# Gate and up projections of a mixture of experts: unscaled tokens stationary instead of scaled tokens moving

### What is the reference?

```python
def _moe_linear(x, router_w, expert_w):      # x [T, din], expert_w [E, dout, din], top K = 2 of E = 8
    logits = x @ router_w.T
    vals, idx = jax.lax.top_k(logits, K)
    probs = jax.nn.softmax(vals, axis=-1)
    combine = jnp.einsum('tk,tke->te', probs, jax.nn.one_hot(idx, n_exp))
    for e in range(n_exp):
        out = out + combine[:, e:e + 1] * (x @ expert_w[e].T)
    return out
g = _moe_linear(xt, router_gate, w_gate)     # 256 -> 1024
u = _moe_linear(xt, router_up, w_up)         # 256 -> 1024
d = _moe_linear(jax.nn.silu(g) * u, router_down, w_down)   # 1024 -> 256
```

### What was edited?

Gate and up now have the unscaled tokens stationary (normed, transposed and split once for each tile: xmh, xml) and 512 weight columns moving. Each of the 128 pieces (16 weights, 4 tiles, 2 halves of 1024) is six matmuls into one of four banks; VectorE multiplies it by the coefficient and adds it into acc in SBUF (ScalarE writes some first pieces). The gate half of acc goes through Silu on ScalarE; the product of gate and up is transposed by TensorE in eight jobs of four float32 blocks, and split. Six pieces stand in the last attention group, and MID_START goes from 6 to 3. The router of the down projection has the intermediate stationary. The ring of split weights goes from four to eight.

```diff
-MID_START = 6
+MID_START = 3
...
-SPLIT_AT = {(G - 1, 8): 0, (G - 1, 11): 1}
-X_AT = {(G - 1, k): i for i, k in enumerate((2, 4, 6, 9, 12))}
...
-W_RING = 4
+SPLIT_AT = {(G - 1, 6): 0, (G - 1, 9): 1}
+PIECES_AT = {(G - 1, k): k - 7 for k in range(7, KT)}
...
+UNITS = [(0, 0), (1, 0)] + [(0, e) for e in range(1, E)] + [(1, e) for e in range(1, E)]
+GATES_DONE = UNITS.index((0, E - 1)) + 1
+AHEAD = 6
+PIECES = [(w, t, h) for w in range(AHEAD) for t in range(TT - 1) for h in range(2)] + \
+        [(w, TT - 1, h) for w in range(AHEAD) for h in range(2)] + \
+        [(w, t, h) for w in range(AHEAD, 2 * E) for t in range(TT) for h in range(2)]
+W_RING = 8
+W_EARLY = 5
+HF = FI // 2
...
+CHAIN = [("out", 2), ("s_norm", 0), ("s_turn", 1), ("s_u", 1), ("s_0", 1), ("s_1", 1), ("s_2", 1), ("s_3", 1), ("s_4", 1),
+         ("s_5", 1), ("s_y", 2), ("g_stats", 1), ("g_norm", 1), ("g_parts", 1), ("g_clean", 1), ("m_stats", 1),
+         ("m_norm", 0), ("m_turn", 1), ("r_logits", 2), ("r_pick", 0)]
+CHAIN_SPLITS = {"s_norm": 2, "s_2": 3, "s_5": 4, "m_norm": 5, "r_pick": 6}
+CHAIN_HIGHS = {"out": 2, "s_0": 3, "s_3": 4, "s_y": 5, "m_turn": 6}
+TAIL = [("v", len(PIECES_AT) - 1), ("g", len(PIECES_AT))]
+def add_part(lag=1):
+    q = sum(item[0] == "g" for item in TAIL) + len(PIECES_AT)
+    TAIL.append(("g", q))
+    if q - lag > max(item[1] for item in TAIL if item[0] == "v"):
+        TAIL.append(("v", q - lag))
+    return q
+for name, n in CHAIN:
+    TAIL.append((name, TT - 1))
+    if name in CHAIN_HIGHS:
+        TAIL.append(("h", CHAIN_HIGHS[name]))
+    if name in CHAIN_SPLITS:
+        TAIL.append(("l", CHAIN_SPLITS[name]))
+    for _ in range(n):
+        add_part()
+catch_up = AHEAD * 2 * (TT - 1)
+while True:
+    q = add_part()
+    w, t, h = PIECES[q]
+    if q == catch_up + 3:
+        TAIL += [("h", 7), ("l", 7)]
+    if q == catch_up + 2 * AHEAD - 1:
+        TAIL += [("h", 8), ("l", 8)]
+    if w >= AHEAD and (t, h) == (1, 1):
+        TAIL += [("h", w + 3), ("l", w + 3)]
+    n = q - (len(PIECES) - 8 * (2 * E - GATES_DONE)) - 4
+    if n >= 0 and n % 6 == 0 and n // 6 < 2 * TT:
+        TAIL.append(("silu", n // 6))
+    if q == len(PIECES) - 2 * TT - 1:
+        break
+for j in range(2 * TT):
+    q = len(PIECES) - 2 * TT + j
+    TAIL += [("g", q)] + ([("v", q - 1)] if j == 0 else [])
+    TAIL += [("v", q), ("i", j)]
+    if j >= 3:
+        TAIL.append(("turn", j - 3))
+    if j >= 3:
+        TAIL.append(("low", j - 3))
+    if j == 3:
+        TAIL += [("h", 18), ("l", 18)]
+DOWN = [(0, 0), "5", (0, 1), "6", (1, 0), "7", (1, 1), (0, 2), (0, 3), (1, 2), (1, 3)] + \
+       [(e, t) for e in range(2, E) for t in range(TT)]
+LAST_TURNS = (5, 6, 7)
...
@@ build
-            xm = sb(s, "xm", [P, TT, D])
+            xmh = sb(s, "xmh", [P, KC, T], F16)
+            xml = sb(s, "xml", [P, KC, T], F16)
...
+            acc = sb(s, "acc", [P, 2, TT, FI])
...
@@ gpsimd
-            def scale_tokens(i):
-                r, e, t0, t1 = X[i]
-                if i == 0:
-                    pool.wait_ge(sem("k_mm"), K_UNITS * B)
-                    pool.wait_ge(sem("v_mm"), V_UNITS * B)
-                pool.wait_ge(sem("cmb_done"), t1)
-                need(pool, "xcT_mm", i - 1)
-                for t in range(t0, t1):
-                    ins = nc.gpsimd.tensor_scalar(xg[:, i % 2, t - t0, :], xm[:, t, :], cmb[:, TT * r + t, e:e + 1], None,
-                                                  ALU.mult)
-                ins.then_inc(sem(f"xg_ready{i % 2}"), 1)
...
@@ tensor
-            def transpose_tokens(i):
-                r, e, t0, t1 = X[i]
-                if i == 0:
+            def part(q):
+                w, t, h = PIECES[q]
+                if q == 0:
+                    pe.wait_ge(sem("v_done"), V_UNITS * G)
                     pe.wait_ge(sem("max_done"), 2 * NP * G)
-                    pe.wait_ge(sem("row_done"), G)
-                elif i == X_SECOND:
+                if q >= 4:
+                    pe.wait_ge(sem(part_out(q - 4)[0]), part_out(q - 4)[1])
+                if (t, h) == (0, 0):
+                    pe.wait_ge(sem("wlo_done"), w + 1)
+                pe.wait_ge(sem("xml_ready"), t + 1)
+                tokens = slice(P * t, P * t + P)
+                for kc in range(KC):
+                    c = slice(FI * kc + HF * h, FI * kc + HF * h + HF)
+                    for m, (a, b_) in enumerate(((xmh, 0), (xmh, 1), (xml, 0))):
+                        last = mm(ps[:, part_bank(q), :], a[:, kc, tokens], w16(w, b_)[:, c], kc == 0 and m == 0,
+                                  kc == KC - 1 and m == 2)
+                last.then_inc(sem("part_mm"), 1)
+            def turn_intermediate(j):
+                pe.wait_ge(sem("inter"), j + 1)
+                if j == 0:
                     pe.wait_ge(sem("exp_done"), 2 * KT * G)
-                pe.wait_ge(sem(f"xg_ready{i % 2}"), i // 2 + 1)
-                need(pe, "xcl_ready", i - 1)
-                for t in range(t1 - t0):
-                    for kc in range(KC):
-                        o = ps[:, token_bank(i), P * (2 * kc + t):P * (2 * kc + t) + P]
-                        last = nc.tensor.transpose(o, xg[:, i % 2, t, P * kc:P * kc + P], ident[:, :])
-                last.then_inc(sem("xcT_mm"), 1)
-            def gate_part(n, e, t0, t1):
-                if e == 0 and t0 == 0:
-                    pe.wait_ge(sem("wlo_done"), n + 1)
-                    if n == 0:
-                        pe.wait_ge(sem("v_done"), V_UNITS * G)
-                if n == 0:
-                    pe.wait_ge(sem("xcl_ready"), X.index((0, e, t0, t1)) + 1)
-                tokens = slice(P * t0, P * t1)
-                for kc in range(KC):
-                    c = (kc * E + e) * P
-                    for m, (a, b_) in enumerate(((wh, xch), (wh, xcl), (wl, xch))):
-                        last = mm(ps[:, gate_bank(n), tokens], a[:, n, c:c + P], b_[0][:, e, kc, tokens],
-                                  e == 0 and kc == 0 and m == 0, e == E - 1 and kc == KC - 1 and m == 2)
-                return last
+                need(pe, "ilo_done", j - 1)
+                for n in range(IT // 2):
+                    last = nc.tensor.transpose(ps[:, j % 2, P * n:P * n + P], i32[:, j % 2, P * n:P * n + P], ident[:, :])
+                last.then_inc(sem("iT_mm"), 1)
...
+            for name, n in TAIL:
+                if name == "g":
+                    part(n)
+                elif name == "turn":
+                    turn_intermediate(n)
+                elif name not in ("h", "l", "v", "i", "low", "silu"):
+                    event(name, 1, n)
+            for item in DOWN:
+                if item in ("5", "6", "7"):
+                    turn_intermediate(int(item))
+                    continue
+                e, t = item
+                w = 2 * E + e
+                if t == 0:
+                    pe.wait_ge(sem("wlo_done"), w + 1)
+                    if e < 2:
+                        last_part = len(PIECES) - 3 + 2 * e
+                        pe.wait_ge(sem("part_out"), part_out(last_part)[1])
+                    else:
+                        need(pe, "y_added", e - 2)
+                if e == 2 and t == 0:
+                    pe.wait_ge(sem("ilo_done"), 2 * TT)
+                if e == E - 1 and t == 2:
+                    pe.wait_ge(sem("lgm_in"), TT + 1)
+                if e < 2:
+                    pe.wait_ge(sem("ilo_done"), 2 * t + 2)
+                o = down_place(e, t)
+                for it in range(IT):
+                    c = slice(D * it, D * it + D)
+                    for n, (a, b_) in enumerate(((ih, 0), (ih, 1), (il, 0))):
+                        last = mm(o, a[:, it, P * t:P * t + P], w16(w, b_)[:, c], it == 0 and n == 0,
+                                  it == IT - 1 and n == 2)
+                if e == E - 1:
+                    last.then_inc(sem("d_last"), 1)
+                elif t == TT - 1:
+                    last.then_inc(sem("d_mm"), 1)
+                if e == 0:
+                    if t == 0:
+                        pe.wait_ge(sem("oT_done"), G)
                     for it in range(IT):
+                        for n, part_ in enumerate((ih, il)):
+                            last = mm(ps[:, 2, 2 * E * t:2 * E * t + 2 * E], part_[:, it, P * t:P * t + P],
+                                      rdp[:, it, :, :].rearrange("p n e -> p (n e)"), it == 0 and n == 0,
+                                      it == IT - 1 and n == 1)
+                    if t == TT - 1:
+                        last.then_inc(sem("rd_mm"), 1)
...
@@ scalar
-            def split_tokens(i):
-                r, e, t0, t1 = X[i]
-                act.wait_ge(sem("xcT_mm"), i + 1)
-                if i == 0:
-                    act.wait_ge(sem("clo_done"), 4 * B)
-                    act.wait_ge(sem("f_mm"), 4 * TT)
-                if r == 1:
-                    act.wait_ge(sem("main_mm"), 2 * KT * G)
```

(195 more changed lines are left out.)

150 lines of the change are left out of this document (36 added, 114 removed).

### What did one profiled run look like?

How to read it: one execution, slowest core, us unless ns; L and a number is a source line. 1 busy time by engine, 2 the same in 40 slices (tenths; PEclk the granted TensorE clock), 3 DMA queues, 4 the chain that set the end, 5 groups by cost and what they waited for, 6 DMA issues and landing times.

```text
span 993.7 us, 35153 instructions
## 1 busy us (share of the span) xinstructions
PE 925.3 (93%) x15320; PEld 611.8 (62%) x15320; DVE 606.9 (61%) x1039; ACT 535.0 (54%) x1025; POOL 202.1 (20%) x233
## 2 busy tenths in 40 slices
PE   5579889999999999999999998998899999999998
PEld 2256556656656665666665665666778544446887
DVE  6556665767576466667765866775764774435422
ACT  5367766677676766656575666655735522112100
POOL 4211122121111212112121221313546100000000
PEclk9799999999999999999999999999899999999999
DMA  8677485553735442454344344324220432232100
GB/s 307 204 233 237 104 263 133 156 178 100 198 92 146 143 128 66 130 122 132 91 128 122 94 134 129 81 58 155 88 83 18 156 128 84 89 123 86 43 1 22
DMA packets 70843, 123.83 MB, mean 125 GB/s; under 512 B 34770, under 2 KB 46082, under 8 KB 67428
## 3 DMA queue, kind: packets, MB, share of 16 engines
q1 hardware_dynamic: 69812, 119.84, 40.4%
q0 software_dynamic: 592, 1.42, 0.4%
q10 hardware_dynamic: 288, 0.33, 0.1%
HBM read 64.88 MB, written 17.32 MB: 83 GB/s over the span
## 4 chain that ended last, share of the span: by engine, by line
PE 74%; ACT 9%; DVE 7%; issue 4%; SPq 3%; DMA 2%; POOL 1%; ACTq 0%; POOLq 0%; DVEq 0%
PE ps L717 72%; ACT p L1103 4%; SPq L472 3%; DVE mpart L1346 2%; DVE cl L1325 1%; ACT k L1086 1%; ACT kh L1087 1%; PE ps L837 1%; DMA c32b<-in_ctxT 1%; ACT ch L1070 1%; POOL xg L658 1%; PE ps L867 1%; DMA ks<-kh 1%; DVE wl L1377 0%; ACT L1103 0%
## 5 line engine op out<-in xcount | busy, mean ns | idle before, releaser
L1346 DVE TENSOR_REDUCE mpart<-ps 128x2 f32<-128x800 f32 (+1 forms) x256 | 252.4, 989 | 145.0 <-PE ps L717 144.0
L1103 ACT ACTIVATE p<-ps 128x512 f32<-128x512 f32 (+1 forms) x416 | 225.7, 596 | 180.0 <-PE ps L717 178.9
L646 POOL TENSOR_TENSOR kl<-k,kh 128x400 f16<-128x400 f32 (+1 forms) x128 | 120.1, 939 | 445.0 <-ACT kh L1087 445.0
L717 PE MATMUL ps<-p,v 128*17 128x64 f32 x6656 | 133.3, 224 | 0.0
L717 PEld LDWEIGHTS ps<-p,v 128*17 128x17 f32 x6656 | 99.6, 99 | 37.5 <-issue 36.0
L717 PE MATMUL ps<-wvh,ch 128*128 128x256 f16 (+1 forms) x416 | 114.5, 275 | 0.8 <-issue 0.8
L717 PE MATMUL ps<-wvh,cl 128*128 128x256 f16 (+1 forms) x416 | 113.4, 273 | 0.0
L717 PE MATMUL ps<-wvl,ch 128*128 128x256 f16 (+1 forms) x416 | 113.4, 273 | 0.0
L717 PE MATMUL ps<-xcl,wh 128*128 128x512 f16 (+2 forms) x384 | 112.8, 308 | 0.0
L717 PE MATMUL ps<-xch,wh 128*128 128x512 f16 (+2 forms) x384 | 112.7, 308 | 0.0
L717 PE MATMUL ps<-xch,wl 128*128 128x512 f16 (+2 forms) x384 | 112.7, 308 | 0.0
(11 more groups left out here) (210 smaller groups left out, 1390.0 us busy)
## 6 DMA issues: line engine op xcount, KB each, us to landing
ks<-kh SPq DMA_DIRECT2D x256, 100.1 KB
w<-in_wgu SPq DMA_DIRECT2D x16, 1024.0 KB, 4.9
ks<-kl SPq DMA_DIRECT2D x128, 100.1 KB
w<-in_wd SPq DMA_DIRECT2D x8, 1024.0 KB, 4.8
c32a<-in_ctxT SPq DMA_DIRECT2D x16, 400.5 KB, 5.1
cparts<-ch SPq DMA_DIRECT2D x8, 800.5 KB, 6.2
cparts<-cl SPq DMA_DIRECT2D x8, 800.5 KB, 8.1
c32a<-in_ctxT SPq DMA_DIRECT2D x12, 400.0 KB, 3.3
```

Source lines behind the costliest of these rows:

```text
L646: nc.gpsimd.tensor_tensor(kl[:, mt, k0:k0 + w], k32[:, ku % 2, 0:w], kh[:, mt, k0:k0 + w], ALU.subtract).then_inc(sem("klo_done"), 1)
L717: return nc.tensor.matmul(o, lhsT, rhs, start=start, stop=stop, skip_group_check=shared)
L1103: nc.scalar.activation(p32[0:n, step % PRING, BANK * side:BANK * side + BANK], ps[0:n, side, :], ACT.Exp, scale=DH ** -0.5).then_inc(sem(" ...
L1346: nc.vector.reduce_max(mpart[:, j0:j0 + 3:2, quarter], o.rearrange("p (b c) -> p b c", b=2)[:, :, 0:w], AX.X).then_inc(sem("max_done"), 1)
```

### What were the times without the change?

| what | us |
|---|---|
| median of 3 runs (lowest, highest) | 997.72 (995.42, 998.7) |
| the profiled execution: its own time | 995.52 |
| the profiled execution: its span | 993.7 |
| TensorE busy in the span | 925.3 (93%) |
| VectorE busy | 606.9 (61%) |
| ScalarE busy | 535.0 (54%) |
| GpSimd busy | 202.1 (20%) |

### What was expected?

The prediction took TensorE to set the time where the change acts. Transposes 10.5, waits 3 and the last attention group 4, minus 4 of new waits, made about 14 us less than 997.7: 984 us, range 974 to 994.

### Faster or slower?

The kernel now needs 1.5% less time.

| | before | after |
|---|---|---|
| median of the runs compared, us | 998.21 | 982.39 (982.11 to 983.93) |
| ratio of after to before | | 0.985, 95% interval 0.9833 to 0.9867 |
| span of the profiled execution, us | 993.7 | 980.6 |
| TensorE busy, us | 925.3 | 905.7 |

A forecast was written before the change was run, and what follows sets the result against it.

The forecast's parts named there:

- Transposes off TensorE: Expert block: 128 transposes of scaled tokens (14 us) go, 32 of the intermediate (3.5 us) come, 10.5 us off TensorE.
- 3 us for waits: Expert block: some 3 us of TensorE waits go with the transposes, like those between 760 and 770 us.
- Router of down: Router of the down projection: 64 short matmuls for 16 long ones, taken as even.
- The last attention group: Stretches from 690 us where TensorE idles: six pieces of 1.29 us and three fewer token splits give 4 us back.
- MID_START, the step that failed: Attention groups wait for earlier small blocks; with VectorE delaying the last tile's chain, together some 20 us, ending at 1004.
- New waits: Last tile's small blocks and around the last transposes: 4 us of new waits allowed, from VectorE's pieces and chain work.
- The sum: Whole kernel: 10.5 + 3 + 4 - 4, about 14 us less than 997.7.

### Why was the prediction right, and where it was right by luck?

**Outcome and main cause.** The prediction was 984 us with a range of 974 to 994, and 982.39 us was measured (ratio 0.985 to the kernel before). About half of the 15 us comes from the new form of the expert block: with both moves of the schedule undone, the changed kernel has the ratio 0.993 (0.9911 to 0.9948), 7 us faster than before. The other half, 8 us, comes from the two moves of the schedule together: MID_START 3, by which the small blocks of each tile stand three steps earlier in the attention groups, and six pieces (of six matmuls of 512 columns each) in the last attention group. The first half holds all else that changed: transposes and token scaling gone, the router of down, Silu in place of an exponential and a reciprocal, the ring of eight weights and the weight splits two steps earlier. Of these only the transposes were tested by a run of their own.

**Transposes off TensorE, 10.5 us (128 gone, 32 new).** The mechanism was right, and in the changed kernel the price too: 112 like transposes put back into it cost 10.3 us by the medians and about 12 by the ratios, 0.09 to 0.11 us each. But that is not what they cost in the old kernel. With 78 of the 128 left out of the kernel before, 8.6 us by the same price, it gained 2.8 us (ratio 0.9973). In its last 19 us of token jobs (a job scales, transposes and splits tokens for one expert) TensorE and GpSimd, which needed 1.83 us to scale two tiles, took turns; half of the transposes stood beside the scaling and cost nothing, and 4.6 us of them gave 2.4 us. The change takes away the scaling, the splits and the transposes at once, so the prediction's 10.5 us for the transposes and 3 us for waits belong to one item there and do not simply add up. How much of the miss outside those 19 us is the granted clock, which was 0.50 instead of 0.94 from 710 to 715 us in that run, stays open.

**Router of down, taken as even.** It gained a little. Two chunks of a down stage in the changed kernel's chain, one of 24 matmuls and 16 short ones of the router, the other of 24 alone:

```profile
894.57 3.00 PE ps L748 x40
898.06 2.62 PE ps L748 x24
```

Sixteen short ones hold TensorE for 0.38 us, so 64 take 1.5 us, where 16 long ones at 0.215 us took 3.4 us.

**The last attention group, 4 us from pieces put into its idle time.** The size was right: with the pieces moved behind the group, the changed kernel took 985.15 us beside 996.24 us of the kernel before, ratio 0.9885 instead of 0.985, 3.5 us. But the step did not ask what lets the pieces in: with MID_START at 6 they gain nothing (0.993 in the group and 0.993 behind it, each within some 2 us). Nor did it ask for the clock: without the pieces TensorE was granted 0.50 from 696 to 708 us, and 0.86 with them.

**MID_START, the step that failed.** The prediction had it only as a danger, that "the earlier MID_START makes the attention groups wait for small blocks". It was a gain of 8 us: with 6 put back the changed kernel took 989.45 us, ratio 0.993. Up to the last group nothing moved beyond the 4 us by which all the kernels profiled here differ there; in the last group the third tile's gelu, with two table loads of 1.28 us, its norm and its router had stood in the middle, among the weight splits, and now stand three steps earlier, the gelu at the group's start. The last group took 31.5 us with 3 and 36.7 us with 6. In the kernel before, 3 instead of 6 gives only 2.4 us, ratio 0.9976 with an interval that reaches 1.0003. So the number gains most together with what else changed in the group. How its 8 us divide between the table loads, the waits and the clock was not separated.

**New waits, 4 us along the last tile's small blocks and at the last transposes.** Undersized. VectorE takes 0.747 us for a piece and not 0.69. From 740 to 760 us it is busy for 19.3 of 20 us, and in the 40 us from 720 TensorE idles for 4.6 us. The last transposes, which wait for VectorE's low parts, idle it for another 2.8 us:

```profile
PE ps L748 <- DVE w16a L1381: 3.5, 1, 3.5
PE ps L881 <- DVE il L1414: 2.8, 3, 2.3
PE ps L894 <- DVE xn L1303: 2.7, 2, 2.3
```

The second and third lines, with a wait of 1.6 us for VectorE's adding of a piece, stand in those 40 us and at the last transposes; together TensorE idles there for 4.6 + 2.8 = 7.4 us instead of 4. The first line is the weight split inside the last group.

**The sum.** It came out within 2 us, and that was luck: two errors cancel. For the expert block it had 10.5 + 3 - 4 = 9.5 us, and 7 us were measured with both moves of the schedule undone; for the last group it had 4 us, and the two moves of the schedule together gave 8.

**What stays open.** By the profiles, what lies behind the last group fell by 8.6 us without the moved pieces (283.0 to 274.4). The transposes behind it, some 108 at 0.11 us less 32, the router's 1.9 us and the waits (3.3 before, 7.4 after) make 6.2 us of it; the narrower matmuls of before another 1 us (12 of 128 columns held TensorE for 0.67 us, three of 512 for 0.645). The rest was not traced. That VectorE's load is what makes the chain's waits is read from the trace; no run took it away. Nor did a run put back the ring of four weights or the old steps of the weight splits.

### What carries over to other kernels?

A scaling of the moving side, and the transposes that it brings, can be put behind a linear product, here into the addition of the pieces; count it as the whole pipeline that goes, engine by engine, and ask in each stretch which of its engines set the pace and which work stood beside another's. Filling the idle time of a stage need not pay by itself: here it gave 3.5 us at one place of the small blocks and nothing at another. Look for table loads and splits in the middle of such a stage and move them to its edge before work is put in. When TensorE is relieved by work for VectorE, sum VectorE over the shortest stretch in which it has a chain to serve as well, not over the steady part.

### What did the runs show of the hardware?

Half clock came behind stretches in which TensorE was partly idle, and doubled the price of what came next. With MID_START 6, TensorE was busy for 3.0 of the 6 us from 690 us, at a granted clock of 0.99, and was granted 0.50 for the 9 us behind them, the first pieces included; a granted clock of 0.50 is the level of 1.2 GHz, 1.00 that of 2.4 GHz. At 0.50 two matmuls of a piece took 0.85 us (702.59 to 703.44), and with the clock back they took 0.43 us (706.47 to 706.90):

```profile
702.59 1.06 PE L748 MATMUL ps<-w16a,xmh 128*128 128x512 f16 x2
703.44 0.63 PE L748 MATMUL ps<-w16a,xml 128*128 128x512 f16 x1
706.47 0.59 PE L748 MATMUL ps<-w16a,xmh 128*128 128x512 f16 x2
706.90 0.38 PE L748 MATMUL ps<-w16a,xml 128*128 128x512 f16 x1
```

The Trainium skill, page "TensorE: Matmul & The Clock Gate", section "What's actually happening", says that the array's clock is gated to half when TensorE has been idle, and names these same two levels; the trace agrees, with 0.50 and 1.00 in stretches of one kernel, and the half level behind a stretch that was half idle. The Trainium skill, page "ScalarE: Activation LUTs", section "What ACT_TABLE_LOAD costs", has 1283 ns for the load, and the trace has 1283 ns too. The same section adds a drain of about 1380 ns to each switch of tables. This trace shows none: with MID_START 6 the load began 0.02 us behind the exponential before it, the gelu 0.02 us behind the load, and gelu and two loads together took 2.99 us.

VectorE took 747 ns for the 128 x 512 multiply and add out of PSUM with a coefficient for each partition, and 746 ns for the multiply alone with such a coefficient, where the product of the same size with a constant factor took 692 ns (out of PSUM in the kernel before, out of SBUF in the changed one). That the coefficient makes the difference is likely and was not shown by a run of its own. By the two chunks of the down stage, matmuls with 16 moving columns and a new stationary block each came every 0.024 us (16 in 0.38 us).
